# A fused Perceiver layer on eight cores: load order, integer ternary weights, and a transposed layout for the relative bias

### What does this kernel compute?

```python
x = x + xattn(layernorm(x), ctx_768)      # layernorms with gain and bias; q = x1@Wq+bq, k = x2@Wk+bk, v = x2@Wv+bv
                                          # softmax(q k^T * 512**-0.5) @ v @ Wo + bo, one head of 512
x = x + attn(layernorm(x))                # 16 heads of 32 over 64 positions:
    scores = clip(q @ k^T / sqrt(32), -1e5, 1e5)
    scores = scores + einsum('bhid,ijd->bhij', q, rel_emb[i - j + max_seq - 1])
    a = softmax(scores); a = a / (a.sum(-1) + 1e-8)
    x += (a @ v) @ Wo + bo
def ternary(w):
    scale = max(mean(abs(w)), 1e-8)
    return clip(round(w / scale), -1, 1)
x = x + gelu(layernorm(x) @ ternary(W1).T + b1) @ ternary(W2).T + b2      # 512 -> 2048 -> 512
```

### What does the change do?

It has these parts; all else in the diff follows from them (names, semaphores, banks).

- The vectors load second; Wq and Wk of the cross attention load in four pieces each, and the two projections go source block by source block.
- W1's loads come ahead of the self-attention weights; the last quarter of W2 comes after the relative bias.
- Ternary: multiply by 1/scale into int32 (the conversion rounds), then clip into fp16. VectorE does both passes, for four halves of W2 ScalarE does the first.
- The relative bias is laid out position by position with the eight heads of a half innermost. Each half is stored in two DMAs, the first half issued by SyncE, the second by ScalarE.
- The value bias is added when the attention output is copied in its turned form; the output biases and b2 no longer come by partition broadcasts.
- The probabilities are turned and weighted in three pieces; the two halves of the scores sit in separate sets of banks, with the value projections between them.
- The context's normalization factors are widened by VectorE and turned by TensorE in one transpose for two batches.
- The residual parts are 384 and 128 wide; the fillers that keep TensorE going are 96x96 fp16 products of zeros, five for each one before.

```diff
-    PARTS = (slice(0, D // 2), slice(D // 2, D))
+    PARTS = (slice(0, 3 * D // 4), slice(3 * D // 4, D))
-    WIN = HALF + L
-    PITCH = HP * WIN + HALF
+    WIN = 2 * L
+    PITCH = HP * (WIN + L)
+        def skew_store(eng, half):
+            eng.wait_ge(s["gs_taken_v"], half + 1)
+            eng.wait_ge(s["gs_taken_a"], half + 1)
+            for v in range(2):
+                rows = slice(v * L, (v + 1) * L)
+                dst = bass.AP(tensor=skew[half].tensor, offset=v * L * (PITCH - HP), ap=[[PITCH, L], [1, HP * WIN]])
+                eng.dma_start(dst, gs[half][rows].rearrange("p b h -> p (b h)")).then_inc(skew_stored[half], 16)
+        def skew_load(eng, half):
+            src = bass.AP(tensor=skew[half].tensor, offset=(L - 1) * HP, ap=[[PITCH - HP, P], [1, L * HP]])
+            eng.wait_ge(skew_stored[half], 2 * 16)
+            eng.dma_start(rsk[half].rearrange("p l h -> p (l h)"), src).then_inc(skew_loaded[half], 16)
...
-            weight(xwq, "xWq", "xwq_loaded")
             sp.dma_start(vec[:, :], A["vec"]).then_inc(s["vec_loaded"], 16)
-            weight(xwkT, "xWkT", "xwk_loaded")
+            for c in range(KD):
+                sp.dma_start(xwq[:, c, :], A["xWq"][c * P:(c + 1) * P, :]).then_inc(xwq_loaded[c], 16)
+            for c in range(KE):
+                sp.dma_start(xwkT[:, c, :], A["xWkT"][c * P:(c + 1) * P, :]).then_inc(xwk_loaded[c], 16)
             for g in GROUPS:
                 context(g)
...
             weight(xwo[:, :, :], "xWo", "xwo_loaded")
+            for i in range(4):
+                sp.wait_ge(s["chunk_scored"], (1, 2, 2, NCH)[i])
+                src = A["W1T"].rearrange("(c p) f -> p c f", p=P)[:, :, i * (F // 4):(i + 1) * (F // 4)]
+                sp.dma_start(w1raw[i], src).then_inc(w1_loaded[i], 16)
             weight(awq[:, :, :], "aWq", "awq_loaded")
...
-                dst = bass.AP(tensor=skew[half].tensor, offset=0, ap=[[HALF * (PITCH - 1), P // HALF], [PITCH, HALF], [1, HP * WIN]])
-                sp.dma_start(dst, gs[:, sl, :].rearrange("p h r -> p (h r)")).then_inc(skew_stored[half], 16)
...
-                src = bass.AP(tensor=skew[half].tensor, offset=HALF - 1,
-                              ap=[[PITCH - 1, P], [WIN, HP], [1, L]])
-                sp.dma_start(rsk[:, sl, :], src).then_inc(skew_loaded[half], 16)
...
             def keep_warm(bank, n):
-                for i in range(n):
-                    pe.matmul(bank[:, 0:P], ident_f[:, :], ones_f[:, :], start=True, stop=True)
+                for i in range(5 * n):
+                    pe.matmul(bank[0:96, 0:96], zeros_h[:, :], zeros_h[:, :], start=True, stop=True)
...
+            def project_by_source(dsts, w, kk, src, loaded, done, final=None):
+                for c in range(kk):
+                    pe.wait_ge(loaded[c], 16)
+                    for m, (bank, at) in enumerate(dsts):
+                        ins = pe.matmul(bank[:, at:at + P], w[:, c, m * P:(m + 1) * P], src[:, c, :], ...)
...
-                    dve.scalar_tensor_tensor(out=dst[:, sl, :], in0=src[:, sl, :], scalar=thr[:, i // 4:i // 4 + 1],
-                                             in1=sgn[i % NSGN].rearrange("p (a b) -> p a b", a=4)[:, sl, :], op0=ALU.is_gt,
-                                             op1=ALU.min).then_inc(s["ternary_done"], 1)
+                    dve.tensor_scalar(wint[i][:, sl, :], (w1raw + w2raw)[i][:, sl, :], winv[:, i // 4:i // 4 + 1], None,
+                                      ALU.mult).then_inc(s["whole"], 1)
+                dve.tensor_scalar(dst[:, sl, :], wint[i][:, sl, :], -1.0, 1.0, ALU.max, ALU.min).then_inc(s["ternary_done"], 1)
```

More of the change, by code:

```diff
@@ L85, in build_program @@
         w1t = sb("w1t", [P, KD, F], F16)
-        small = sb("small", [P, 128])
+        small = sb("small", [P, 112])
         junk = sb("junk", [P, WP // 2], F16)
@@ L129, in build_program @@
         w2t = view(xt_area, 0, [P, KF, D], F16)
[L130 to L134, removed]
+        wint = [v.bitcast(I32) for v in w1raw + w2raw]
+        gs = [view(wk_area, half * HP * WIN, [P, WIN, HP]) for half in range(2)]
+        rsk = [view(wk_area, (H * WIN) + half * HP * L, [P, L, HP]) for half in range(2)]
         ssb = sb("ssb", [P, H, L])
@@ L189, in build_program @@
-                 "y_turned yT_taken q_ps q_taken g_ps gs_taken_v gs_taken_a k_ps k_taken v_ps v_taken "
-                 "att_scored clipped added row_max row_negmax row_sub row_exp row_sum row_scale values_turned probs_taken "
-                 "values_ps values_taken ctx_turned ctxT_taken ao_ps x1_biased x2_ready z_turned zh_ready zl_ready "
+                 "summed summed_v w_spread w_step thr_ready round_done whole ternary_done "
+                 "y_turned yT_taken q_ps q_taken q_taken_v g_ps gs_taken_v gs_taken_a k_ps k_taken v_ps v_taken "
@@ L194, in build_program @@
         raw_loaded = [sem(f"raw_loaded{g}") for g in range(NG)]
+        xwq_loaded = [sem(f"xwq_loaded{i}") for i in range(KD)]
+        xwk_loaded = [sem(f"xwk_loaded{i}") for i in range(KE)]
         w1_loaded = [sem(f"w1_loaded{i}") for i in range(4)]
@@ L201, in width @@
             return P if j < FT else TAIL
-        GROUPS = (0, NG - 1) + tuple(range(1, NG - 1))
+        GROUPS = (0, 1, NG - 1) + tuple(range(2, NG - 1))
         CHUNKS = tuple(range(NCH - 2)) + (NCH - 1, NCH - 2)
@@ L268, in _ @@
[L268 to L272, removed]
             sp.wait_ge(s["weighted"], NCH)
             for i in range(4):
+                if i == 3:
+                    skew_store(sp, 0)
+                    for half in range(2):
+                        skew_load(sp, half)
+                    weight(awo[:, :, :], "aWo", "awo_loaded")
@@ L287, in _ @@
[L287 to L294 removed]
+            sp.wait_ge(s["xv_ps"], 3)
@@ L295, in _ @@
+            sp.dma_start(fb2, A["fb2"]).then_inc(s["rows_loaded"], 16)
+            for half, sl in enumerate(PARTS):
                 sp.wait_ge(s["out_ready"], half + 1)
@@ L363, in _ @@
                                scale=g2s[:, c:c + 1]).then_inc(s["a_taken"], 1)
+            for c in range(KC):
+                act.copy(kT[:, c, :], hbank[2][:, c * P:(c + 1) * P]).then_inc(s["a0_taken"], 1)
             key_out(GROUPS[0])
-            key_out(GROUPS[1])
-            key_out(GROUPS[2])
-            key_out(GROUPS[3])
+            act.wait_ge(s["cq_ps"], 1)
+            act.activation(cq, hbank[3][:, P:P + 1], ACT.Identity, bias=0.0, scale=SCALE).then_inc(s["cq_taken"], 1)
+            for n in range(1, 4):
+                key_out(GROUPS[n])
             def rstd_out(n):
@@ L392, in _ @@
             exponentials(0)
-            rstd_out(3)
-            for n in range(1, NCH):
-                exponentials(n)
+            exponentials(1)
+            rstd_out(NCH - 1)
+            exponentials(2)
+            exponentials(3)
             act.wait_ge(s["shift_ready"], 1)
@@ L521, in _ @@
             ins.then_inc(s["x_turned"], 1)
-            keep_warm(tb[0], 8)
+            keep_warm(tb[0], 3)
+            def project_by_source(dsts, w, kk, src, loaded, done, final=None):
+                first = {id(bank): m for m, (bank, _) in reversed(list(enumerate(dsts)))}
+                last = {id(bank): m for m, (bank, _) in enumerate(dsts)}
+                for c in range(kk):
+                    pe.wait_ge(loaded[c], 16)
+                    if final is not None and c == kk - 1:
+                        pe.wait_ge(s[final], 1)
+                    for m, (bank, at) in enumerate(dsts):
+                        ins = pe.matmul(bank[:, at:at + P], w[:, c, m * P:(m + 1) * P], src[:, c, :],
+                                        start=(c == 0 and first[id(bank)] == m), stop=(c == kk - 1 and last[id(bank)] == m))
+                        if c == kk - 1 and m in done:
+                            ins.then_inc(s[done[m]], 1)
             def turn_keys(first, n):
@@ L592, in _ @@
             ins.then_inc(s["cq_ps"], 1)
+            turn_keys(4, 4)
+            pe.wait_ge(s["a_centred"], 1)
+            scores(0, 0)
+            turn_keys(8, 2)
+            scores(0, 1)
+            turn_keys(10, 2)
+            scores(0, 2)
+            turn_keys(12, 2)
+            spread_rstd(0)
+            turn_keys(14, 5)
+            scores(1, 0)
+            turn_keys(19, 2)
+            spread_rstd(1)
+            scores(1, 1)
+            turn_keys(21, 2)
             scores(1, 2)
-            spread_rstd(1)
-            turn_keys(22, 4)
             pe.wait_ge(s["cq_taken"], 1)
-            spread_rstd(2)
             for c in range(KC):
                 scores(2, c)
+            spread_rstd(2)
+            turn_keys(23, 3)
             def turn_probs(n):
@@ L652, in _, with bias_first, ao_bias @@
                         ins.then_inc(s["c_turned"], 1)
-                if part is x1:
-                    keep_warm(u_ps, 7)
-            keep_warm(u_ps, 3)
+            def bias_first(banks, i):
+                pe.wait_ge(s["bo_loaded"], 32)
```

(117 more changed lines are left out.)

406 lines of the change are left out of this document (193 added, 213 removed).

### What does the profiler show before the change?

The page is one execution under the profiler, slowest core; times in us unless marked ns, Lnnn a source line. Parts: engine busy times, 40 slices in busy tenths (PEclk is TensorE's granted clock), DMA queues, the critical chain, the costliest instruction groups (busy, mean ns, idle before and its releaser), DMA issues.

```text
span 129.7 us, 2596 instructions; the slowest of 8 cores (126.0 to 129.7 us)
## 1 busy us (share of the span) xinstructions
PE 109.1 (84%) x1052; PEld 85.0 (66%) x1052; DVE 72.6 (56%) x173; ACT 69.3 (53%) x148; POOL 13.9 (11%) x20
## 2 busy tenths in 40 slices
PE   5975989999999999999993796940898993899991
PEld 5865979646387543369982795930555782899880
DVE  0402081999944282522263371807459797999952
ACT  4002206953617611004499859999355997769600
POOL 2100003245351000000005000000000001600000
PEclk9998699999999999999999869999559999689999
DMA  4999999999999999999999981223430000000002
GB/s 99 137 313 310 297 341 331 289 281 282 339 248 346 279 222 349 336 274 313 296 276 376 291 279 46 36 87 103 107 81 0 0 5 0 3 0 5 0 0 81
DMA packets 15535, 24.17 MB, mean 186 GB/s; under 512 B 2850, under 2 KB 7204, under 8 KB 15524
## 3 DMA queue, kind: packets, MB, share of 16 engines
q1 hardware_dynamic: 15524, 24.02, 62.8%
HBM read 22.97 MB, written 1.05 MB: 185 GB/s over the span
## 4 chain that ended last, share of the span: by engine, by line
PE 62%; DMA 18%; ACT 9%; DVE 5%; issue 3%; SPq 1%; POOL 0%; ACTq 0%
DMA skew<-wk_area 8%; PE s_ps L503 8%; PE s_ps L539 7%; PE s_ps L800 7%; DMA vec<-in_vec 7%; PE t_ps L531 6%; ACT junk L407 6%; PE t_ps L503 5%; PE t_ps L620 5%; DMA wk_area<-skew 3%; PE s_ps L809 3%; PE t_ps L809 3%; PE t_ps L513 2%; PE t_ps L554 2%; PE s_ps L620 2%
## 5 line engine op out<-in xcount | busy, mean ns | idle before, releaser
L513 PE MATMUL t_ps<-ones_f,ident_f 128*128 128x128 f32 x90 | 13.7, 305 | 1.5 <-POOL ident_f L304 1.5
L351 ACT COPY xt_area<-t_ps 128x384 f32<-128x384 f32 (+1 forms) x26 | 10.8, 477 | 5.6 <-PE t_ps L531 5.6
L513 PEld LDWEIGHTS t_ps<-ones_f,ident_f 128*128 128x128 f32 x90 | 12.6, 218 | 1.7 <-POOL ident_f L304 1.5
L860 DVE BATCH_NORM_STATS2 kst<-raw_area 128x6 f32<-128x384 f32 (+1 forms) x26 | 12.6, 545 | 0.0
L531 PEld LDWEIGHTS t_ps<-ident_f,raw_area 128*128 128x128 f32 (+1 forms) x78 | 8.2, 141 | 5.5 <-issue 5.3
L531 PE MATMUL t_ps<-ident_f,raw_area 128*128 128x128 f32 (+1 forms) x78 | 10.8, 276 | 0.4 <-ACT xt_area L351 0.3
L910 DVE SCALAR_TENSOR_TENSOR w1t<-xt_area,small,pb_area 128x1024 f16<-128x1024 f32 x6 | 7.4, 1281 | 5.6 <-ACT pb_area L415 5.6
L539 PE MATMUL s_ps<-xt_area,a_sb 128*64 128x512 f32 (+1 forms) x48 | 10.1, 516 | 0.2 <-ACT xt_area L351 0.2
L318 POOL TENSOR_TENSOR krs<-kve,minus_half 128x4 f32<-128x4 f32 (+1 forms) x7 | 6.8, 965 | 25.7 <-DVE kve L866 25.7
L310 POOL TENSOR_TENSOR small<-small,minus_half 128x1 f32<-128x1 f32 x3 | 1.7, 557 | 70.5 <-DVE small L836 66.7
L800 PE MATMUL s_ps<-awv,w1t 128*128 128x128 f16 x128 | 8.7, 240 | 0.3 <-ACT awv L476 0.3
(11 more groups left out here) (171 smaller groups left out, 198.3 us busy)
## 6 DMA issues: line engine op xcount, KB each, us to landing
raw_area<-in_ctx SPq DMA_DIRECT2D x12, 384.0 KB, 10.9
xt_area<-in_W1T SPq DMA_DIRECT2D x4, 1024.0 KB, 16.7
raw_area<-in_W2T SPq DMA_DIRECT2D x4, 1024.0 KB, 13.9
wk_area<-in_xWq SPq DMA_DIRECT2D x1, 1024.0 KB, 8.8
xwo<-in_xWo SPq DMA_DIRECT2D x1, 1024.0 KB, 15.4
awq<-in_aWq SPq DMA_DIRECT2D x1, 1024.0 KB, 17.1
awk<-in_aWk SPq DMA_DIRECT2D x1, 1024.0 KB, 16.3
awv<-in_aWv SPq DMA_DIRECT2D x1, 1024.0 KB, 17.3
```

The lines of the kernel that those rows point to most:

```text
L351: act.copy(xT[j // CH][:, u, :, at:at + m], tb[i % 3][:, 0:KC * P].rearrange("p (c k) -> p c k", c=KC)[:, :, 0:m]).then_inc(s["key_taken"], 1)
L513: pe.matmul(bank[:, 0:P], ident_f[:, :], ones_f[:, :], start=True, stop=True)
L860: dve.bn_stats(kst[0:m, g, k, :], raw[0:m, u, j, 0:DC]).then_inc(s["key_stats"], 1)
```

### How long did it take before?

| | us |
|---|---|
| median of 3 runs (lowest to highest) | 132.32 (131.82 to 139.38) |
| the profiled execution | 131.37 |
| its span on the slowest core | 129.7 |
| PE / PEld / DVE / ACT / POOL busy | 109.1 / 85.0 / 72.6 / 69.3 / 13.9 |
| mean granted TensorE clock, by core | 0.934 to 0.947 |

### What happened to the run time?

Run time went down by 12.3%.

The kernel takes 115.81 us, the median of 4 runs (115.25 to 116.11), against 132.07 us before: a ratio of 0.8775, 95% interval 0.870 to 0.885.

A forecast was written before the change was run, and what follows sets the result against it. The chain of waits bounds the kernel at four places the change acts on; elsewhere TensorE runs nearly without a gap. As written, 132.3 - 4 - 2.5 - 7 - 1.5 + 0.5 = 116.8 us; predicted 117 us, range 110 to 125.

The forecast's parts named there:

- Front: First projection: vectors ahead and weight in four pieces let three quarters of it run during the loads; 4 us less.
- The doubt that the context's arrival would hold part of this back: Front: one DMA queue still brings everything, so context arrival may hold back part of the 4 us.
- W1: ScalarE's magnitude sums of late W1, 63.65 to 72.11 us: early magnitudes give 2.5 us, not 8.5.
- Relative bias: Store 10.94 us and load 4.16 us on the chain: longer runs, two issuing engines, 8 us together, 7 us less.
- Softmax: Softmax and tail: half the exponentials in one instruction, bias added in TensorE, smaller second parts; 1.5 us less.
- Tail: Ternary conversion in two VectorE passes instead of one, W2's last part later; 0.5 us back.
- The way to the other side: Small zero fillers no longer hold TensorE's clock; 20 us come back, 137 us; chance of slower 0.05.

The follow-up runs named there:

- the kernel with the extra fillers: 25 more small fillers where TensorE waits for the first exponentials of the self attention, against the kernel after the change; 125.68 and 125.54 us.

### Why the prediction came out right, and where its steps missed

The prediction was 117 us, the measured time 115.8 us (ratio to before 0.8775, 0.870 to 0.885). The gain of 16 us comes from taking TensorE's waits away at three places, and with them most of the stretches at the lower clock. On the profiled cores, 15.7 us apart, 4.9 us are gained by the start of the weighted context (the vectors and the first weight land sooner), 5.2 us around the query projection (the sums of W1 no longer stand before it), and 3.2 us between the copied bias and the next output projection (a faster store of the relative bias, with the value projections run inside its wait). Runs that put back one of them in the kernel after bear this out: the vectors or the whole weights cost 3.6 to 4.7 us, late W1 cost 4.2 us, a store slower than the old one 15 us. The other parts of the change have no run of their own.

That the number came so close is luck. One step of the forecast failed, several terms were mis-sized, and the errors cancelled: the bias and the softmax gave 5.3 us less than their 8.5 us, and stretches that the sum did not hold or had too small gave 6.5 us more. The sum itself held a slip: its terms add up to 117.8 us, not the 116.8 us written.

- **Front, 4 us forecast, 3.7 us measured** at the first scores (25.7 us before, 21.9 us after), 4.9 us at the start of the weighted context. The picture of three quarters of the first projection running during the loads did not come about: its 32 products run without a gap, 8.4 to 12.2 us into the span. What paid is that they start 3 us earlier and at the full clock (3.81 us instead of 5.45 us). The doubt that the context's arrival would hold part of this back was right: TensorE waits 1.0 us for it, until 16.7 us. With either half undone, the vectors behind the weight or the weights whole, the projection starts at 9.6 to 11.1 us, falls to the lower clock on most cores, and the kernel takes 120.5 or 119.4 us. Part of that is the clock: a core with late vectors that started at 9.6 us and kept 1.00 ended at 112.0 us, against 111.0 us for cores of the unchanged kernel at 1.00.
- **W1, 2.5 us forecast, 4.2 us measured** with W1's loads, sums and threshold put back late (median spans 115.3 against 111.1 us). The 2.5 us by which the sums stick out beyond the normalization were right. The step left out that TensorE stands partly idle meanwhile: its granted clock then falls, and four products of the query projection take 0.85 instead of 0.45 us. The query projection and the bias products gained 2.7 us that the sum did not hold.
- **Relative bias, 7 us forecast: the step that failed.** It put store and load at 8 us together instead of 15.1 us and took the difference off as if nothing else stood beside them. The price came out: from the issue of the first half's store to the addition of its bias it takes 8.1 us. The overlap was wrong. The split of the store alone, put into the kernel before, moved the bias 3.0 us forward and the time by nothing (ratio 1.0003): the value projections, behind W2's threshold and in part at the lower clock (0.58), ended at 98.2 us, and at 97.8 us in that run. In the kernel after they run inside the bias's wait, and there a slow store is the bound: as one transfer whose slowest dimension is two it takes 19.1 us, and the kernel 131.0 us. So the split is worth nothing in the old order, and in the new one a slow enough store takes the whole gain back; how much a store of the old speed would cost there no run shows. An estimate: issued at 68.7 us, with 10.9 us for the store and 4.2 us for the load, it would let the bias be added at about 84 us instead of 76.9 us. From the copied bias to the output projection the profiled core gained 3.2 us, not 7 plus 1.5.
- **Softmax, 1.5 us gain forecast, a loss measured.** From the bias addition of the second half of the heads to the output projection it took 6.7 us before (97.1 to 103.8 us) and 9.4 us after (80.1 to 89.5 us). TensorE has nothing to do from 80.0 to 81.4 us, because ScalarE, after 1.1 us of issuing the second half's store, finishes sums of W2 before the exponentials, and on about half the cores the clock then falls to 0.5; on a core where it held the stretch took 7.4 us. The output bias that TensorE now adds as products stands on the chain there too (1.28 us).
- **Tail, 0.5 us loss forecast, 1.0 us gain measured.** The loss is there: from the last hidden product to the end it takes 10.1 us instead of 9.7 us, and from about 101 to 109 us the chain runs through the passes of the ternary conversion (744 and 694 ns a half on VectorE, against 1,281 ns in one pass). What the step left out is the clock: the hidden products took 7.3 us at 1.00 instead of 8.7 us with their first part at 0.50.
- **The way to the other side**, fillers of zeros that fail to hold the clock, did not happen: the query projection behind 50 of them runs at 1.00.

### What carries over to other kernels?

A wait on the chain is worth what the next-latest chain leaves: before crediting a faster transfer, look at when the other engines reach the same point, and move their work into the wait in the same change. Read the granted clock beside every gap of TensorE: of the 4.2 us that the late sums of W1 cost, the wait itself explains 2.5 us, and behind it stood products at the lower clock. Where a transfer on the chain is slow, look at the size of its slowest dimension before its length of run: two transfers of 64 rows took 4 us where one with a slowest dimension of two, with the same runs of 4 KB, took 19.

### What did the runs show of the hardware?

- A store's time went by its outer (slowest) dimension: 384 KB with an outer dimension of 4 took 10.9 us to land, 512 KB with 2 took 19.1 us, each beside the other half's store; two transfers of 64 rows (512 KB together) took about 4 us, transfers of 32 rows 2.1 us each. The Trainium skill, "DMA: Bandwidth & Descriptors", in the section "Why a DMA increments its semaphore by 16 and not by 1", says that a copy runs on the largest number of engines up to 16 that divides the slowest dimension of both sides. By that rule of the Trainium skill these ran on 4, 2, 16 and 16 engines. The traces agree for the slow two: while they ran, 0.24 (82.0 to 86.8 us) and 0.13 (80.0 to 87.9 us) of the core's 16 DMA engines were busy, about 4 and 2. The times agree in order, not in ratio: 96 KB and 256 KB an engine took 10.9 and 19.1 us.
- Idle stretches of TensorE of 1.4 us (at 80 us) and of 1.8 to 3.2 us (between 8 and 11 us) brought the clock to 0.50 on some cores and not on others of the same execution. Their length alone did not decide: before the first projection, cores fell after 1.8 us and kept 1.00 after 3.0 us. The fall at 80 us cost 2.5 us of span; the one at the front made 32 products take 5.4 and 6.5 us instead of 3.8 us on two cores.
- A granted clock between the two levels, 0.81, holds from about 13 us on in some executions, on pairs of cores: in one of the kernel with the extra fillers, cores 2 and 3 were at 0.83 in the mean while 0, 1, 6 and 7 were at 1.00, with spans of 123 against 110 to 111 us, and cores 4 and 5 went to 0.81 only at about 80 us. The unchanged kernel showed it in three of four executions on one chip and in none of four on another. The Trainium skill, "TensorE: Matmul & The Clock Gate", Part 1, tells of a peak-current limit at 13/16 of the clock for a whole die once three of its cores run dense products. The level agrees (13/16 is 0.81), the extent does not, since here pairs fell while the other cores of the same die stayed.
